# Two-layer cross-attention and expert kernel: first weight quarters loaded in the output stage, first gather without other transfers, layer 1's gate applied after the gather

## The edit

The raw weight buffers move out of the expert stage to a level that the output and routing stages share with it, and the split parts of the even quarters lie in the attention weights' buffer, which is free by the end of the output projection. The output stage issues the loads of quarter 0 (layer 1) or of quarters 0 and 1 (layer 0) right behind the store of the running sum. The routing stage makes quarter 0's high part on ScalarE, and in layer 1 issues quarter 1's loads behind the gate store. The expert stage begins with gathers alone; the next weight load waits for the first expert's gathers. Each gather has a semaphore of its own. In layer 1 the table holds the rows without the gate, stored in the output stage, and ScalarE multiplies each expert's gathered rows by their gates before they are transposed. The diff is cut: the turned expert stage of layer 0 is changed in the same way as the one shown, without the scaling.

```diff
@@ -1143,13 +1143,18 @@
                     rows = lambda t, w: t[0:NT, w].rearrange("(b p) d -> p b d", p=NQ)
                     sp.dma_start(rows(acc, slice(0, D)), x_all[:]).then_inc(stored, 16)
 
+                    w1_raw, w2_raw, _, w_early = ahead_w
+                    for q in range(1 if gated else 2):
+                        e, part = divmod(q, w1.shape[2] // TW)
+                        cols = slice(part * TW, (part + 1) * TW)
+                        sp.dma_start(w1_raw[:, q], w1[e, :, cols].rearrange("(c p) n -> p c n", p=P)).then_inc(w_early[q], 16)
+                        sp.dma_start(w2_raw[:, q], w2[e, cols, :].rearrange("(c p) n -> p c n", p=P)).then_inc(w_early[q], 16)
                     for r in range(SLOT_MAX // NQ):
                         at = slice(NT + r * NQ, NT + (r + 1) * NQ)
                         sp.dma_start(acc[at, :], zero[:, 0:D]).then_inc(stored, 16)
                         sp.dma_start(table[at, :], zero[:]).then_inc(stored, 16)
-                    if not gated:
-                        sp.wait_ge(rows_ready, 1)
-                        sp.dma_start(rows(table, slice(0, D)), xn[:]).then_inc(stored, 16)
+                    sp.wait_ge(rows_ready, 1)
+                    sp.dma_start(rows(table, slice(0, D)), xn[:]).then_inc(stored, 16)
 
                 @block.vector
...
@@ -1370,18 +1376,21 @@
             @block.sync
             def _(sp):
                 rows = lambda w: table[0:NT, w].rearrange("(b p) d -> p b d", p=NQ)
-                if gated:
-                    sp.wait_ge(scaled, NB)
-                    sp.dma_start(rows(slice(0, D)), xn[:]).then_inc(stored, 16)
                 with nc.allow_non_contiguous_dma(reason="eight gates at the end of each row"):
                     sp.dma_start(rows(slice(D, TABLE_W)), gates[:]).then_inc(stored, 16)
+                if gated:
+                    e, part = divmod(1, w1.shape[2] // TW)
+                    cols = slice(part * TW, (part + 1) * TW)
+                    sp.dma_start(w1_raw[:, 1], w1[e, :, cols].rearrange("(c p) n -> p c n", p=P)).then_inc(w_early[1], 16)
+                    sp.dma_start(w2_raw[:, 1], w2[e, cols, :].rearrange("(c p) n -> p c n", p=P)).then_inc(w_early[1], 16)
                 sp.wait_ge(stored, 16 * (3 + 2 * (SLOT_MAX // NQ)))
 
             @block.scalar
             def _(act):
-                if gated:
-                    for b in range(NB):
-                        nc.scalar.activation(xn[:, b], xn[:, b], ACT.Copy, scale=gate[:, b:b + 1]).then_inc(scaled, 1)
+                act.wait_ge(w_early[0], 32)
+                for raw, high in ((w1_raw, even[0]), (w2_raw, even[2])):
+                    for c in range(DC):
+                        nc.scalar.activation(high[:, c], raw[:, 0, c], ACT.Copy)
 
             @block.gpsimd
...
@@ -1490,10 +1499,9 @@
     TURN_AT = 1
     with ExitStack() as ctx:
         st = Stage(nc, ctx, tag)
-        w1_raw = st.sb("w1_raw", [P, 2, DC, FQ * P], F32)
-        w2_raw = st.sb("w2_raw", [P, 2, FQ, D], F32)
-        w1_hi, w1_lo = st.sb("w1_hi", [P, 2, DC, FQ * P], F32R), st.sb("w1_lo", [P, 2, DC, FQ * P], F32R)
-        w2_hi, w2_lo = st.sb("w2_hi", [P, 2, FQ, D], F32R), st.sb("w2_lo", [P, 2, FQ, D], F32R)
+        w1_raw, w2_raw, even, w_early = ahead_w
+        w1_hi, w1_lo = (even[0], st.sb("w1_hi", [P, DC, FQ * P], F32R)), (even[1], st.sb("w1_lo", [P, DC, FQ * P], F32R))
+        w2_hi, w2_lo = (even[2], st.sb("w2_hi", [P, FQ, D], F32R)), (even[3], st.sb("w2_lo", [P, FQ, D], F32R))
...
@@ -1513,7 +1521,8 @@
         b_in, b2_in = st.sem("b_in"), [st.sem(f"b2_in{i}") for i in range(2)]
         w1_hi_d, w1_lo_d, w2_hi_d, w2_lo_d = (st.sem(n) for n in ("w1_hi_d", "w1_lo_d", "w2_hi_d", "w2_lo_d"))
         rows_to_set = st.sem("rows_to_set")
-        rows_set, gathered = st.sem("rows_set"), [st.sem(f"gathered{i}") for i in range(XR)]
+        rows_set, gathered = st.sem("rows_set"), [[st.sem(f"gathered{i}_{s}") for s in range(NS)] for i in range(XR)]
+        x_gated = st.sem("x_gated")
         x_turned, x_hi, x_lo = st.sem("x_turned"), st.sem("x_hi"), st.sem("x_lo")
         h_done, h_val_d, h_hi_d, h_lo_d = (st.sem(n) for n in ("h_done", "h_val_d", "h_hi_d", "h_lo_d"))
...
@@ -1544,12 +1553,13 @@
                                  ).then_inc(w_in[par], 16)
 
                 sp.dma_start(b1[:], b1_cols).then_inc(b_in, 16)
-                load(0, 0)
-                load(0, 1)
 
                 def program(e, ep, i, last):
                     for q in range(NQD):
                         u = ep * NQD + q
+                        if e == 0 and q == 0:
+                            for s in range(NS):
+                                sp.wait_ge(gathered[0][s], 16)
                         if not last or u + 2 < 2 * NQD:
                             sp.wait_ge(w1_lo_d, (e * NQD + q + 1) * FQ)
...
@@ -1572,7 +1582,7 @@
                         nc.gpsimd.indirect_dma_start(
                             out=xg[:, par, s], out_offset=None, in_=table,
                             in_offset=bass.IndirectOffsetOnAxis(ap=rows_from[:, par, s:s + 1], axis=0)
-                        ).then_inc(gathered[par], 16)
+                        ).then_inc(gathered[par][s], 16)
 
                 gather(0)
...
@@ -1594,6 +1604,13 @@
 
             @block.scalar
             def _(act):
+                def x_scale(e):
+                    ring = e % XR
+                    for s in range(NS):
+                        act.wait_ge(gathered[ring][s], (e // XR + 1) * 16)
+                        nc.scalar.activation(xg[:, ring, s, 0:D], xg[:, ring, s, 0:D], ACT.Copy,
+                                             scale=xg[:, ring, s, D + e:D + e + 1]).then_inc(x_gated, 1)
+
                 def x_high(e, par):
                     for s in range(NS):
                         act.wait_ge(x_turned, e * NS + s + 1)
@@ -1602,12 +1619,14 @@
 
                 def w_high(par, uses, c):
 
-                    act.wait_ge(w_in[par], uses * 32)
-                    nc.scalar.activation(w1_hi[:, par, c], w1_raw[:, par, c], ACT.Copy).then_inc(w1_hi_d, 1)
-                    nc.scalar.activation(w2_hi[:, par, c], w2_raw[:, par, c], ACT.Copy).then_inc(w2_hi_d, 1)
-
-                for c in range(FQ):
-                    w_high(0, 1, c)
+                    if uses == 1:
+                        act.wait_ge(w_early[par], 32)
+                    else:
+                        act.wait_ge(w_in[par], (uses - 1) * 32)
+                    nc.scalar.activation(w1_hi[par][:, c], w1_raw[:, par, c], ACT.Copy).then_inc(w1_hi_d, 1)
+                    nc.scalar.activation(w2_hi[par][:, c], w2_raw[:, par, c], ACT.Copy).then_inc(w2_hi_d, 1)
+
+                x_scale(0)
                 x_high(0, 0)
...
@@ -1624,6 +1643,8 @@
                             if q < NQD - 1 or ahead(ep, last):
 
                                 w_high((u + 1) % 2, i * NQD + (u + 1) // 2 + 1, f)
+                            if q == NQD // 2 and f == TURN_AT - 1 and ahead(ep, last):
+                                x_scale(e + 1)
                             if q == NQD // 2 and f == TURN_AT and ahead(ep, last):
                                 x_high(e + 1, 1 - ep)
...
@@ -1639,11 +1660,13 @@
                                                 ALU.subtract).then_inc(x_lo, 1)
 
                 def w_low(n, par, c):
-                    dve.wait_ge(w1_hi_d, n * FQ + c + 1)
-                    nc.vector.tensor_tensor(w1_lo[:, par, c], w1_raw[:, par, c], f32(w1_hi[:, par, c]),
+                    if n > 0:
+                        dve.wait_ge(w1_hi_d, (n - 1) * FQ + c + 1)
+                    nc.vector.tensor_tensor(w1_lo[par][:, c], w1_raw[:, par, c], f32(w1_hi[par][:, c]),
                                             ALU.subtract).then_inc(w1_lo_d, 1)
-                    dve.wait_ge(w2_hi_d, n * FQ + c + 1)
-                    nc.vector.tensor_tensor(w2_lo[:, par, c], w2_raw[:, par, c], f32(w2_hi[:, par, c]),
+                    if n > 0:
+                        dve.wait_ge(w2_hi_d, (n - 1) * FQ + c + 1)
+                    nc.vector.tensor_tensor(w2_lo[par][:, c], w2_raw[:, par, c], f32(w2_hi[par][:, c]),
                                             ALU.subtract).then_inc(w2_lo_d, 1)
 
                 for c in range(FQ):
...
@@ -1679,9 +1702,9 @@
                 def turn(e):
 
                     par = e % XR
-                    pe.wait_ge(gathered[par], (e // XR + 1) * (16 * NS))
                     for s in range(NS):
 
+                        pe.wait_ge(x_gated, e * NS + s + 1)
                         pe.wait_ge(x_lo, e * NS + max(s - 1, 0))
                         for c in range(DC):
...
@@ -2044,6 +2070,10 @@
                 attention_pass(nc, f"a{n}", ident, HP, shared, a["ctx_t"], parts, n == 0, passes, g("bk"), g("bv"),
                                queries, attended, g("wo"))
             with ExitStack() as mid:
```

(26 more changed lines are left out.)

7 lines of the change are left out of this document (3 added, 4 removed).

## The program it belongs to

```python
x = x + L0_xattn(layernorm(x), ctx)          # 16 heads of 64, 722 keys
x = x + L0_ffn(layernorm(x))                 # each expert chooses 400 tokens, hidden 2048, gelu
x = x + L1_xattn(layernorm(x), ctx)          # 16 heads of 32
x = x + L1_ffn(layernorm(x))                 # each token chooses one expert, capacity 200, hidden 512, relu

def L0_ffn(x):                               # Wg (512, 8), W1 (8, 512, 2048), W2 (8, 2048, 512)
    S = sigmoid(x @ Wg).T
    G, I = top_k(S, 400)
    hid = gelu(einsum('ekh,ehf->ekf', x[I], W1) + b1[:, None, :])
    out = (einsum('ekf,efh->ekh', hid, W2) + b2[:, None, :]) * G[..., None]
    return zeros_like(x).at[I.reshape(-1)].add(out.reshape(-1, 512))

def L1_ffn(x):                               # Wr (512, 8), W1 and W2 (8, 512, 512)
    probs = softmax(x @ Wr + br)
    gate, idx = max(probs), argmax(probs)
    pos = cumsum(one_hot(idx)) * one_hot(idx)
    combine = gate * (pos < 200) * one_hot(idx)[..., None] * one_hot(pos, 200)
    expert_in = einsum('nd,nec->ecd', x, combine)      # rows scaled by the gate
    h = relu(einsum('ecd,edf->ecf', expert_in, W1) + b1[:, None, :])
    eo = einsum('ecf,efd->ecd', h, W2) + b2[:, None, :]
    return einsum('ecd,nec->nd', eo, combine)          # and scaled by it again
```

## Baseline

| | |
|---|---|
| time, median of 3 runs | 3959.58 us (3954.74 to 3962.92) |
| profiled execution, its own time | 3949.25 us |
| its span | 3947.1 us |
| TensorE busy | 3627.2 us, 92% |
| VectorE busy | 2535.1 us, 64% |
| ScalarE busy | 2019.5 us, 51% |
| mean granted TensorE clock | 0.957 |
| layer 0: last routing product issued to experts' first instruction | 1902.55 (1.55 long) to 1906.58 |
| layer 0: last ScalarE instruction of the output stage, first of routing on GpSimd | 1834.50, 1836.17 |
| layer 0: last zero store issued, row store issued | 1817.32, 1829.03 |
| layer 1: last zero store issued | 3757.11 |

### One profiled run, no edit

The page is one execution under the profiler, slowest core; times in us unless marked ns, Lnnn a source line. Parts: engine busy times, 40 slices in busy tenths (PEclk is TensorE's granted clock), DMA queues, the critical chain, the costliest instruction groups (busy, mean ns, idle before and its releaser), DMA issues. The chain is left out here.

```text
span 3947.1 us, 57313 instructions
## 1 busy us (share of the span) xinstructions
PE 3627.2 (92%) x21306; PEld 3338.3 (85%) x21306; DVE 2535.1 (64%) x4948; ACT 2019.5 (51%) x4025; POOL 225.4 (6%) x183
## 2 busy tenths in 40 slices
PE   7999999999999999984699999779999999999758
PEld 7899999989999999863699999668999999998546
DVE  5477677766666666646444444357888888887655
ACT  4455555555555555521255445335666666665234
POOL 0100000000000000020011211100000000000204
PEclk9999999999999999987799999889999999999869
DMA  6644444443444444232344544253232332321356
GB/s 204 202 143 142 143 143 143 143 135 110 113 117 118 120 119 120 66 105 82 123 125 126 139 128 134 64 185 105 71 101 77 97 101 70 103 69 43 88 151 166
DMA packets 275595, 466.94 MB, mean 118 GB/s; under 512 B 49104, under 2 KB 185424, under 8 KB 263032
## 3 DMA queue, kind: packets, MB, share of 16 engines
q1 hardware_dynamic: 262264, 443.43, 37.2%
q0 software_dynamic: 13056, 19.86, 2.8%
HBM read 290.35 MB, written 101.76 MB: 99 GB/s over the span
## 5 line engine op out<-in xcount | busy, mean ns | idle before, releaser
L68 PE MATMUL a_up<-c_hi,weights 128*128 128x362 f32 (+1 forms) x3072 | 858.2, 334 | 0.0
L874 ACT ACTIVATE a_probs<-a_sc,a_neg_max 100x722 f32<-100x722 f32 x501 | 432.7, 864 | 697.8 <-DVE a_neg_max L959 697.6
L68 PE MATMUL a_up<-weights,c_hi 128*121 128x512 f32 x2304 | 723.5, 395 | 0.0
L68 PEld LDWEIGHTS a_up<-c_hi,weights 128*128 128x128 f32 x3072 | 556.0, 189 | 1.3 <-DVE a_k_low L933 0.7
L68 PE MATMUL a_up<-c_lo,weights 128*128 128x362 f32 (+1 forms) x1536 | 503.7, 328 | 0.0
L68 PEld LDWEIGHTS a_up<-weights,c_hi 128*121 128x121 f32 x2304 | 422.6, 183 | 90.3
L68 PE MATMUL a_up<-weights,c_lo 128*121 128x512 f32 x1152 | 475.5, 413 | 13.1 <-PEq L108 11.4
L959 DVE TENSOR_REDUCE a_neg_max<-a_sc 100x1 f32<-100x722 f32 x501 | 451.2, 901 | 0.5 <-PE a_sc L806 0.5
L858 ACT ACTIVATE a_kx<-a_up,a_bk 128x362 fp32r<-128x362 f32 (+1 forms) x768 | 387.2, 561 | 122.1 <-PE a_up L68 117.6
L814 PE MATMUL a_tp<-ident,a_probs 100*121 100x100 f32 x3072 | 411.2, 270 | 27.5 <-DVE a_probs L951 23.2
L814 PEld LDWEIGHTS a_tp<-ident,a_probs 100*121 100x121 f32 x3072 | 384.2, 188 | 46.7 <-DVE a_probs L951 29.0
(11 more groups left out here) (269 smaller groups left out, 5483.1 us busy)
## 6 DMA issues: line engine op xcount, KB each, us to landing
f_w_raw<-in_L_w SPq DMA_DIRECT2D x80, 1024.0 KB
c_hi<-ctx_parts SPq DMA_DIRECT2D x32, 1452.0 KB, 7.0
c_lo<-ctx_parts SPq DMA_DIRECT2D x32, 1452.0 KB, 11.4
a_q_in<-queries SPq DMA_DIRECT2D x512, 50.0 KB, 2.3
c_raw<-in_ctx_t SPq DMA_DIRECT2D x16, 1452.0 KB, 6.6
ctx_parts<-c_hi SPq DMA_DIRECT2D x16, 1452.0 KB, 4.9
ctx_parts<-c_lo SPq DMA_DIRECT2D x16, 1452.0 KB, 8.9
a_kx<-a_k_low SPq DMA_DIRECT2D x256, 90.5 KB, 2.2
```

The lines of the kernel that those rows point to most:

```text
L68: last = nc.tensor.matmul(out, w, m, start=(first and n == 0), stop=(final and n == len(todo) - 1))
L874: nc.scalar.activation(probs[:, k % 2, 0:NK].rearrange("p (a n) -> p a n", a=2), scores_at(k, last)[0:NQ, :, 0:KH], ACT.Exp, bias=neg_max[ ...
```

## Timing with the edit

Run time went down by 0.51%.

The changed kernel takes 3940.95 us (median of 5 runs, 3934.37 to 3943.05) against 3959.58 us before: a ratio of 0.9949, 95% interval 0.9937 to 0.9962, so 15 to 25 us less (the medians are 18.6 us apart, the ratio gives 20).

What follows compares the result with a forecast made beforehand. The prediction put the gain in TensorE's idle passages from routing to the first expert product: layer 1 nets 12 to 13 us, layer 0 7 to 8, sum 20, giving 3939.5 us, range 3928 to 3951.

Steps and rivals of the forecast that it cites:

- Routing in layer 1: Layer 1, routing to expert stage: rows stored unscaled a stage earlier, so experts start near 3802 instead of 3812.01, 10 us less.
- First product in layer 1: Layer 1, expert stage start to first product: 9 to 10 us instead of 18.2, 8.5 us less.
- First product in layer 0: Layer 0, expert stage start to first product: about 12 us instead of 22.5, 10.5 us less.
- The queue full of weights: Layer 0's output stage: four 1 MB loads ahead of small stores need 22 us against about 15 us slack, costing 3 us.
- Scaling after the gather: Layer 1's experts: ScalarE scaling adds 1.1 to 1.2 us per expert before transposes, about 6 us over seven experts.
- The sum: Whole kernel: layer 1 nets 12 to 13 us, layer 0 nets 7 to 8 us, together 20 us less.

## Looking back

### Why the prediction was right, and where a term was off

**The main cause.** The change takes 18.6 us off 3959.6 (15 to 25 us by the interval) because it empties the idle passages between routing and the first expert product in both layers. Layer 1's routing stage no longer ends on a 3.2 MB row store that ScalarE's scaling had held back: from its first instruction to the experts' first it takes 25.1 us instead of 35.3, in every profile that stores the rows early, and 35.3 in every one that doesn't. And the first product comes earlier in the expert stage, by 8 to 9 us in layer 1 (about 18 to 9 or 10) and by 9.5 us in layer 0 (22.5 and 20.8 to 12.1). Either half works alone: with the scaling and the store put back in routing, and all else changed, the kernel took 3945.1 us against 3961.1 of the kernel before beside it, with only the early, unscaled rows 3951.6 against 3961.1. Those two gains, 16.0 and 9.5 us, together are 25.5, at the upper edge of the whole change's interval; each is known to 5 us or so. Faster products are not the cause: TensorE was busy for 3637.5 us after and 3627.2 before, at a mean granted clock of 0.958 and 0.957.

**Routing in layer 1, forecast 10 us less: right.** 10.2 us. The reading was that TensorE was done with routing 12.6 us before the expert stage started, so that something else ended the stage, and the only late thing was the store. With the scaling and the store put back into routing, and all else changed, it took 35.3 us again. These lines of the changed kernel's timelines show the new order: the row store issued, routing begun, the gate store and then the next weights behind it, the expert stage:

```profile
3775.81 0.29 SPq L1157 DMA_DIRECT2D table<-k_xn  x1
...
3784.52 0.18 POOL L1397 MEMSET r_tri<- 100x100 bf16 x1 [65.05 <-POOLq L108]
...
3784.51 2.59 SPq L1380 DMA_DIRECT2D table<-k_gates  x1
...
3787.15 11.17 SPq L1384 DMA_DIRECT2D e_w_raw<-in_L_w  x1
...
3798.37 0.50 SPq L1385 DMA_DIRECT2D e_w_raw<-in_L_w  x1
...
3809.64 0.18 POOL L1579 COPY f_rows_from<-slot_rows 100x2 uint32<-100x2 uint32 x1 [23.88 <-POOLq L108]
```

The stage does not wait for the weights' load. The forecast took 2.3 us from the last routing product to the expert stage, read from layer 0; the rows there give 2.5, and layer 1 now has 2.4.

**First product in layer 1, forecast 8.5 us less: right.** 8.5 us (18.2 to 9.7). It has two parts. With quarter 0 ready early but quarter 1's 2 MB loaded beside the gathers, it took 14.1 us: so 4.4 us come from the gathers' having the transfer engines to themselves. The other 4.1 us belong together to the ready and split quarter, to its 2 MB no longer loading beside the gathers, and to a semaphore for each gather; no run parts these. In layer 0 the gathers' being alone gives 3.6 us (16.0 against 12.3).

**First product in layer 0, forecast 10.5 us less: right.** 10.2 us between the profiles before and after, 9.5 between the means of two profiles without (22.5, 20.8) and four with the early loads (12.1 to 12.3).

**The queue full of weights, forecast to cost layer 0's output stage 3 us: wrong, it costs nothing.** The step that failed priced four loads at the store's 186 GB/s, 22 us. That was the rate of one kind of transfer, not of the engines: the store occupied them at a share of 0.58 only, and with the loads in the stretch showed 0.89 and 251 GB/s. The small stores behind the loads were through at 1829.50, 9.9 us later than before (1819.58), and the row store was issued at 1831.35. In all seven profiles, with and without the early loads, it goes out 0.10 to 0.13 us behind VectorE's instruction that declares the rows ready, so the queue was never what it waited for. But the slack is nearly used up: 1.9 us in the changed kernel, and 0.04 us in the variant without scaling, where VectorE came 3 us earlier. The Trainium skill, page "DMA: Bandwidth & Descriptors", section "Why a DMA increments its semaphore by 16 and not by 1", says that a plain transfer is split over the largest number of engines up to 16 that divides the outer sizes, and gives 100 partitions as 10 engines and 128 as 16. The trace agrees: the store from 100 partitions shows a share of 0.57 to 0.58, near 10 of 16, and the starts of both expert stages in the kernel before, with loads of 128 partitions, show 0.97.

**Scaling after the gather, forecast to cost 6 us: too low per expert, about right in sum, by luck.** It was priced at 1.1 to 1.2 us per expert, from 16 pieces in 9.91 us, which is 8 us over seven experts; the forecast took 6 and gave no term for the rest. On the rows just gathered two pieces take 1.33 us, TensorE then waits 1.14 us and its eight transposes spread from 0.85 to 1.17 us: an expert goes from 11.7 to 13.3 us, 1.6 more, 11 us over seven. But the scaling left out made the kernel only 4 to 6 us faster (3936.4 us against 3961.1, where the changed kernel has 3941.0 against 3959.6; the intervals overlap). The scaling hides a wait. At 11.7 us per expert GpSimd, which issues gathers and scatters in one order, comes late with a gather, and TensorE waits; that is paid in the kernel before as well. There VectorE has to wait for one expert's scatters to land before it writes the next results, and with long scatters the rounds come 12.3 to 12.6 us apart, slower than TensorE's 11.7. So the gathers between them slip, until one is issued right behind the next 2 MB of weights. The lines of the kernel before, TensorE's transposes first, then VectorE's wait for the last scatters to land, the long scatter, the next weight load and the gather right behind it, which took 8.0 us to land where the next one took 3.7:

```profile
3870.24 0.87 PE L1687 MATMUL f_xp<-ident,f_xg 100*128 100x100 f32 x8
...
3888.30 1.59 PE L1687 MATMUL f_xp<-ident,f_xg 100*128 100x100 f32 x8 [5.72 <-DMA f_xg<-table,f_rows_from]
...
3902.13 0.85 PE L1687 MATMUL f_xp<-ident,f_xg 100*128 100x100 f32 x8
```

```profile
3868.90 1.29 DVE L1669 TENSOR_TENSOR f_y_val<-f_yp,f_b 100x512 f32<-100x512 f32 x2 [1.46 <-DMA out<-f_y_val,f_rows_to]
...
3871.51 3.92 POOL L1588 DMA_INDIRECT out<-f_y_val,f_rows_to  x1 [2.35 <-DVE f_y_val L1673]
...
3880.10 0.51 SPq L1543 DMA_DIRECT2D f_w_raw<-in_L_w  x1
...
3880.26 1.04 POOL L1572 DMA_INDIRECT f_xg<-table,f_rows_from  x1 [0.30 <-issue]
```

From 3870.24 to 3902.13 two experts take 31.9 us, 8.5 more than at 11.7 each. The other two variants without the scaling show the same wait, and a second, shorter one of 1.1 and 1.6 us; the three with it never do: at 13.3 us per expert the gathers are there in time. From first product to the end it is 116.9 and 117.3 us in the two profiles that waited at one expert, 121.5 and 121.2 in the two that waited at two, and 119.7 to 121.5 in the three with the scaling. So where the wait comes twice, the faster pace gains nothing. The forecast counted the added work and not the wait that it displaces, which stood in the same trace: 5.72 us before 3888.30.

**Not foreseen: 3 us given back in layer 0's experts.** From the first product to layer 1 it takes 629.8 to 630.2 us in the five profiles with the changed layer 0, 626.9 and 627.1 in the two without. It grows evenly: from one expert's transposes to the next one's are 76.5 us instead of 76.2. What differs there is that even quarters' split parts lie in the attention weights' buffer and that each gather is waited for alone. No run parts the two, so the cause is open.

**The sum.** By the passages the change is worth -9.5 + 3.1 in layer 0 and -10.2 - 8.5 + 1.7 in layer 1, -23 us, inside the measured interval; the medians say 18.6 and the forecast was 20. That the forecast's sum is nearer than its parts is luck: the 3 us taken off for the queue, which cost nearly nothing, stand where 3 us were lost in layer 0's experts for another reason.

### What to carry to other kernels

Where all engines idle between two stages, ask which transfer the stage's end waits for, and whether its data existed a stage earlier; a factor that is known late can be applied after the transfer instead of before it. Before pricing work that is added to an engine's pace, look in the same loop for waits on a third engine that appear only at the faster pace: part of the added time is then already being paid. And give small gathers the transfer engines alone at the moment when everything waits for them: 2 MB beside it took the second gather from 4.15 to 8.57 us here, and the one gather that TensorE waits for inside the loop was also issued right behind 2 MB of weights.

### What the runs showed of the hardware that was not expected

- In the output stages the SyncE issue right behind the 3.2 MB store of the running sum (1600 rows from 100 partitions) is held 10.1 us, whether it is a 200 KB store (10.12 us in the kernel before) or a 1 MB load (10.09 us in the changed one), in both layers. It isn't the same everywhere: right behind the equally large row store in routing the gate store was held 7.20 us in the kernel before, and 10.26 us with that store put back into the changed kernel. In layer 0 the second and third load were held 4.8 and 5.0 us and the fourth 1.5 us, where four loads at the start of layer 1's expert stage were held 0.4 to 1.1 us each. Changed kernel, timeline of SyncE's queue:

```profile
1802.13 0.30 SPq L1144 DMA_DIRECT2D acc<-k_x  x1
...
1802.48 10.09 SPq L1150 DMA_DIRECT2D e_w_raw<-in_L_w  x1
...
1812.62 4.76 SPq L1151 DMA_DIRECT2D e_w_raw<-in_L_w  x1
...
1817.42 5.00 SPq L1150 DMA_DIRECT2D e_w_raw<-in_L_w  x1
```

- GpSimd's scatter instructions of the same shape take 1.6 us at one expert and 3.9 us at another. The long ones (3.92 or 3.93 us) occur in all four profiles with an expert pace of 11.7 us and in none of the three with the scaling and 13.3, where layer 1's longest is 1.81 us. In the variant without scaling VectorE worked without a pause through most of both (3853.67 to 3857.68 us beside the scatter of 3854.28, and 3866.41 to 3869.94 beside that of 3867.02). Whether that lengthens them is not shown.
- Passages of unchanged code differ by 8 to 10 us between executions whose spans lie within 0.6% (3930.2 to 3950.7 us), so that two single spans can hide half of an 18 us gain.
